# Moving the scaling of x from GpSimd and VectorE to ScalarE, and two tiles of products from GpSimd to VectorE, in a quantised feed-forward pass

### Which function is being tuned?

```python
def _act_fake_quant(x, clip_factor):
    scale = jax.nn.sigmoid(clip_factor) * jnp.max(jnp.abs(x)) / QMAX
    return jnp.clip(_ste_round(x / scale), -QMAX - 1.0, QMAX) * scale
...
xq = _act_fake_quant(x, clip_x[0])
gate = jnp.einsum('bsh,ih->bsi', xq, _weight_fake_quant(w_gate))
up = jnp.einsum('bsh,ih->bsi', xq, _weight_fake_quant(w_up))
h = _act_fake_quant(jax.nn.silu(gate) * up, clip_down[0])
```

### What does the change do?

GpSimd no longer scales x; ScalarE does it for all four row tiles, with one activation each (`x * rq + x_shift`, where `x_shift = -mean * rq` is precomputed), at the end of its turn, after tile 5. The products of tiles 0 and 3 move from GpSimd to VectorE, so ScalarE makes two copies of up in a turn and not four. Tiles 1 and 4 stay with GpSimd.

```diff
-POOL_TILES = (0, 1, 3, 4)
+POOL_TILES = (1, 4)
-SCALE_AFTER = 1
+SCALE_AFTER = FT - 1
...
             @block.gpsimd
-                def scale_x(b, first=False):
-                    if not first:
-                        pool.wait_ge(rounded.sem, rounded.at(b - 1, 2))
...
-                    pool.tensor_tensor(rows, x[:, tiles, :], mean_rstd[:, tiles, 0]..., ALU.subtract).then_inc(scaled.sem, 1)
-                    pool.wait_ge(scaled.sem, scaled.at(b, 1))
-                    pool.tensor_tensor(rows, rows, rq[:, tiles]..., ALU.mult).then_inc(scaled.sem, 1)
...
                         multiply(b, n, first)
-                        if n == SCALE_AFTER and b + 2 < B:
-                            scale_x(b + 2)
...
-                scale_x(0, first=True)
-                scale_x(1)
...
             @block.vector
                 def round_x(b):
-                    if b:
-                        dve.wait_ge(rounded.sem, rounded.at(b - 1, 2))
...
-                    for t in range(POOL_ROWS, TT):
-                        n = b * TT + t
-                        dve.tensor_scalar(xs[:, t, :], x[:, n, :], mean_rstd[:, n, 0:1], rq[:, n:n + 1], ALU.subtract, ALU.mult)\
-                           .then_inc(dve_scaled.sem, 1)
-                    dve.wait_ge(dve_scaled.sem, dve_scaled.at(b + 1, 0))
-                    dve.wait_ge(scaled.sem, scaled.at(b, 2))
+                    dve.wait_ge(scaled.sem, scaled.at(b, 1))
...
             @block.scalar
+                def scale_x(b):
+                    if b:
+                        act.wait_ge(rounded.sem, rounded.at(b - 1, 2))
+                    if b == OWN:
+                        act.wait_ge(own_rq.sem, 2)
+                    for t in range(TT):
+                        n = b * TT + t
+                        last = act.activation(xs[:, t, :], x[:, n, :], ACT.Identity, bias=x_shift[:, n:n + 1], scale=rq[:, n:n + 1])
+                    last.then_inc(scaled.sem, 1)
...
+                        if i == SCALE_AFTER and b + 2 < B:
+                            scale_x(b + 2)
                         if i == COPY_AFTER and not last:
                             copy_xqt(b + 1)
...
                 act.activation(gate[:, 0, 0:1], ones[:, 0:1], ACT.Silu)
+                scale_x(0)
+                scale_x(1)
                 copy_xqt(0)
```

More of the change, by code:

```diff
@@ L60 @@
 PRODUCTS = 3
-POOL_ROWS = 2
-SCALE_AFTER = 1
+SCALE_AFTER = FT - 1
 ROUND_AHEAD = 1
@@ L1285, in quantised_ffn @@
         rq = sb("rq", [P, NX])
+        x_shift = sb("x_shift", [P, NX])
         peak_all = sb("peak_all", [P, 2])
         peak_turned, level_done = sem("peak_turned"), sem("level_done")
-        setup_quantised(nc, g, sw, sd, level, rq, peak_all, peak_turned, level_done)
+        setup_quantised(nc, g, sw, sd, level, rq, x_shift, peak_all, peak_turned, level_done)
         with ExitStack() as inner:
@@ L1302, in quantised_ffn @@
             hmax = sb("hmax", [P, FT * B])
-            scaled, dve_scaled = sem("scaled", 2), sem("dve_scaled", TT - POOL_ROWS)
+            scaled = sem("scaled")
             rounded = sem("rounded", 2)
@@ L1343, in _ @@
             def _(pool):
-                def scale_x(b, first=False):
-                    if not first:
-                        pool.wait_ge(rounded.sem, rounded.at(b - 1, 2))
[L1349 to L1353, removed]
-                    pool.wait_ge(scaled.sem, scaled.at(b, 1))
-                    pool.tensor_tensor(rows, rows, rq[:, tiles].unsqueeze(2).broadcast_to([P, POOL_ROWS, D]), ALU.mult)\
-                        .then_inc(scaled.sem, 1)
                 def multiply(b, n, first=False):
@@ L1382, in round_x @@
                 def round_x(b):
-                    if b:
-                        dve.wait_ge(rounded.sem, rounded.at(b - 1, 2))
-                    if b == OWN:
-                        dve.wait_ge(own_rq.sem, 1)
-                    for t in range(POOL_ROWS, TT):
-                        n = b * TT + t
-                        dve.tensor_scalar(xs[:, t, :], x[:, n, :], mean_rstd[:, n, 0:1], rq[:, n:n + 1], ALU.subtract, ALU.mult)\
-                           .then_inc(dve_scaled.sem, 1)
-                    dve.wait_ge(dve_scaled.sem, dve_scaled.at(b + 1, 0))
-                    dve.wait_ge(scaled.sem, scaled.at(b, 2))
+                    dve.wait_ge(scaled.sem, scaled.at(b, 1))
                     dve.tensor_scalar(xs[:, :, :], xs[:, :, :], ROUND, ROUND + QMAX, ALU.add, ALU.min).then_inc(rounded.sem, 1)
@@ L1405, in multiply @@
                     dve.wait_ge(silu_done.sem, silu_done.at(b, i + 1))
+                    if b:
+                        dve.wait_ge(hmax_done.sem, hmax_done.at(b - 1, i + 1))
                     dve.scalar_tensor_tensor(h[0:n, i, :], pb[3 + 2 * (i % PRODUCTS)][0:n, :], sw[0:n, 1, i:i + 1],
@@ L1420, in turn @@
                            .then_inc(own_rq.sem, 1)
+                        dve.wait_ge(own_rq.sem, 1)
+                        dve.scalar_tensor_tensor(x_shift[:, own_tiles], mean_rstd[:, own_tiles, 0], -1.0, rq[:, own_tiles],
+                                                 ALU.mult, ALU.mult).then_inc(own_rq.sem, 1)
                     for i in range(FT):
@@ L1591, in level_steps, with setup_quantised @@
     dve.wait_ge(level_done.sem, 3 * n + 3)
-def setup_quantised(nc, g, sw, sd, level, rq, peak_all, peak_turned, level_done):
+def setup_quantised(nc, g, sw, sd, level, rq, x_shift, peak_all, peak_turned, level_done):
     ident, ones, pb, mean_rstd = (g[k] for k in ("ident", "ones", "banks", "mean_rstd"))
@@ L1606, in setup_quantised @@
         diag_done = sem("diag_done")
-        sd_done = sem("sd_done")
+        sd_done, rq_done = sem("sd_done"), sem("rq_done")
         block = ctx.enter_context(nc.Block())
@@ L1617, in _ @@
             others = at(0, OWN * TT)
-            dve.tensor_scalar(rq[:, others], mean_rstd[:, others, 1], level[:, 0, 1:2], None, ALU.mult)
+            dve.tensor_scalar(rq[:, others], mean_rstd[:, others, 1], level[:, 0, 1:2], None, ALU.mult).then_inc(rq_done, 1)
+            dve.wait_ge(rq_done, 1)
+            dve.scalar_tensor_tensor(x_shift[:, others], mean_rstd[:, others, 0], -1.0, rq[:, others], ALU.mult, ALU.mult)
             dve.wait_ge(sd_done, 1)
```

### What did one profiled run look like?

One profiled execution on the slowest core, in us unless ns is written; L12 is line 12 of the kernel. 1 busy time (PEld: TensorE's weight loads), 2 busy tenths in 40 slices (PEclk: granted clock), 3 DMA queues, 4 the chain that ended last, 5 costly groups with the idle time before them and its releaser, 6 DMA issues. The chain is left out here.

```text
span 730.4 us, 9313 instructions; the slowest of 8 cores (725.9 to 730.4 us)
## 1 busy us (share of the span) xinstructions
PE 562.1 (77%) x3356; PEld 294.9 (40%) x3356; DVE 488.6 (67%) x990; ACT 252.7 (35%) x422; POOL 255.4 (35%) x265
## 2 busy tenths in 40 slices
PE   4596989898699899997762777748368999565695
PEld 4343454545346364644341333324222332433363
DVE  2504766895977959696987688877853570653672
ACT  0102535252152525353431677632202344120121
POOL 0200326244080716261822677616001263210351
PEclk9787999998899989998885799868856999789698
DMA  6511201103020101010000741000691000000000
GB/s 202 163 67 31 69 1 32 57 1 127 0 87 1 59 1 59 3 57 2 1 0 20 219 127 30 0 1 1 110 135 15 1 2 1 1 0 0 1 0 30
DMA packets 19781, 31.28 MB, mean 43 GB/s; under 512 B 4293, under 2 KB 12942, under 8 KB 19606
## 3 DMA queue, kind: packets, MB, share of 16 engines
q1 hardware_dynamic: 19734, 30.68, 15.8%
HBM read 28.00 MB, written 2.90 MB: 42 GB/s over the span
## 5 line engine op out<-in xcount | busy, mean ns | idle before, releaser
L445 POOL TENSOR_SCALAR_AFFINE_SELECT pt<-pt 128x1024 f32<-128x1024 f32 x64 | 70.7, 1127 | 165.0 <-ACT pt L529 165.0
L529 ACT ACTIVATE pt<-psum 128x1024 f32<-128x1024 f32 x64 | 62.1, 1022 | 57.1 <-PE psum L686 57.1
L896 DVE TENSOR_REDUCE top<-psum 128x8 f32<-128x264 f32 (+1 forms) x64 | 50.3, 827 | 44.2 <-PE psum L659 44.1
L622 PE MATMUL psum<-wckv,xt 128*128 128x512 f32 x128 | 69.4, 681 | 0.8 <-ACT xt L501 0.8
L1842 POOL TENSOR_SCALAR_AFFINE_SELECT d_pt<-d_pt 128x128 f32<-128x128 f32 (+1 forms) x48 | 23.1, 487 | 87.7 <-ACT d_pt L1915 87.6
L708 PE MATMUL psum<-pt,v 128*32 128x512 f32 x256 | 36.7, 647 | 14.2 <-POOL pt L445 11.3
L622 PEld LDWEIGHTS psum<-wckv,xt 128*128 128x128 f32 x128 | 38.1, 314 | 22.2 <-issue 13.3
L2161 DVE TENSOR_REDUCE d_top<-psum 128x1 f32<-128x384 f32 (+3 forms) x44 | 27.4, 641 | 26.8 <-PE psum L1978 26.2
L1365 POOL TENSOR_TENSOR h<-up,gate 128x512 f32<-128x512 f32 x32 | 41.1, 1302 | 9.9 <-ACT up L1495 9.3
L2015 PE MATMUL psum<-d_pt,d_v 128*32 128x512 f32 (+3 forms) x128 | 43.7, 451 | 0.9 <-ACT d_nd L1872 0.5
L2017 PE MATMUL psum<-d_pt,pick 128*32 128x512 f32 (+3 forms) x128 | 43.8, 452 | 0.0
(11 more groups left out here) (346 smaller groups left out, 1188.6 us busy)
## 6 DMA issues: line engine op xcount, KB each, us to landing
xin<-in_x SPq DMA_DIRECT2D x8, 512.0 KB, 6.2
ctx_t<-in_ctx_t SPq DMA_DIRECT2D x8, 512.0 KB, 4.7
xres<-in_x_mirrored SPq DMA_DIRECT2D x8, 512.0 KB, 3.8
parts_dram<-d_part SPq DMA_DIRECT2D x2, 768.0 KB, 7.6
d_qs<-parts_dram SPq DMA_DIRECT2D x12, 128.0 KB, 6.8
d_ks<-parts_dram SPq DMA_DIRECT2D x12, 128.0 KB, 7.5
rot<-in_rot SPq DMA_DIRECT2D x1, 1024.0 KB, 10.7
raw_weight<-in_l0f_down SPq DMA_DIRECT2D x1, 704.0 KB, 7.1
```

Source lines behind the costliest of these rows:

```text
L445: pool.affine_select(out=p, in_=p, pattern=[[0, 2], [1, S]], compare_op=ALU.is_ge, fill=0.0, base=1, channel_multiplier=-CF).then_inc(mask ...
L529: act.activation(pt[:, n % 2, 2 * i:2 * i + 2, :], quad[:, 2 * i:2 * i + 2, :], ACT.Exp, scale=D ** -0.5)\
L622: last = pe.matmul(KV[:, :], xt[:, k, i:i + CF * (NC - 1) + 1:CF], wckv[:, i, k, :], start=i == 0 and k == 0, stop=i == CF - 1 and k == KT ...
L896: last = dve.tensor_reduce(top[:, t, :, 2 * f:2 * f + 2], quad[:, :, OFF[t]:OFF[t] + 2 * nk].rearrange("p r (e k) -> p r e k", e=2), AX.X, ...
```

### What were the times without the change?

| what | value |
|---|---|
| time, median of 3 | 731.9 us |
| profiled execution, its time / span of its slowest core | 732.11 us / 730.4 us |
| first product of the pass on TensorE starts | 406.19 us |
| reduction over all maxima at the end of the pass (L1436) starts | 480.40 us |
| busy in the whole span: PE, DVE, ACT, POOL | 77%, 67%, 35%, 35% |
| product on VectorE (L1406, 128x512), mean | 745 ns |
| product on GpSimd (L1365), mean | 1302 ns |
| copy of up on ScalarE (L1495), mean | 699 ns |
| largest of a tile on VectorE (L1412), mean | 676 ns |
| pass begins: x of batch 0 scaled by GpSimd (L1352, L1355) | 400.30 to 402.45 us |

### Did it help?

Run time stayed within half a per cent, down by 0.4%.

With the change the kernel took 728.7 us (median of 26 runs) against 731.64 us for the kernel before in the same comparison: ratio 0.996, 95% interval 0.9942 to 0.9977, so 2.9 us or 0.4% faster. The profiled execution took 728.7 us; the span of its slowest core is 727.0 us. In some executions of any of these kernels the cores of one die show a lower granted clock and a longer time; ratios and their intervals are formed without such executions.

The account below looks back on a forecast made before the run. The prediction took a VectorE-GpSimd ring to pace the turns before, and nearly full VectorE and ScalarE, handing over in order, after: 731.9 - 5.3 (turns) + 2.0 (beginning) = 728.6 us, range 724.5 to 732.5.

Parts of the forecast that it names:

- The ring: Pass for the maximum of h: waits between VectorE and GpSimd, 9.0 us around, pace the turn; the change takes scaling out.
- The sum for VectorE: VectorE's load per turn: 7.85 us busy, less 1.68 us of scaling, plus two products of 0.745 us: 7.7 us.
- Which engine paces: Turn of the pass: VectorE and ScalarE nearly full at 7.7 us each, handing over in order, so 8.6 us a turn.
- late gate of tile 0: In each turn TensorE idles behind it; if four activations delay it more, turn 9.4 us, time 735 us; slower: chance 0.10.
- allowance for a handover: Turn put at 8.6 us, not 7.7, because ScalarE and VectorE hand gate and h to each other in order.
- The saving over the turns: Eight turns of the pass, 74.2 us before, at 8.6 us each after: 5.3 us saved.
- The beginning: Start of the pass: ScalarE scales batch 0 behind its table load and batch 1 before the copy: first product 2 us later.
- What follows: Behind the pass: nothing changes, and the pass's end gates all that follows.

### Why was the prediction right in its time and not in its steps?

The forecast was 728.6 us (724.5 to 732.5), faster; measured were 728.7 us. That the two agree to 0.1 us is luck: the pass gave a third less than forecast, and a part that was taken as fixed made up for it.

**The main cause.** Before the change a ring of waits between VectorE and GpSimd set the turn at 9.0 us: VectorE's rounding released GpSimd's scaling, that GpSimd's products, those VectorE's last maxima, and those its own scaling and the next rounding. Two turns in which TensorE's granted clock was 0.83 and 0.84 took 9.62 and 10.18 us. Moving two products a turn from GpSimd to VectorE is what made the kernel faster: with that move alone it took 726.1 us against 731.75 us, with turns of 8.28 us. Moving the scaling to ScalarE, alone, gave 732.4 us: turns of 8.97 us on a nearly full ScalarE, and a start 1.95 us later. On top of the products it costs: 728.7 us for both, and a pass of 78.31 us against 75.44, 1.93 us of the difference by the later start.

**The ring.** The forecast read the ring from the trace before and said that it would vanish. Both bear out: with either half of the change alone an engine is full or nearly so (VectorE with 8.21 of 8.28 us, ScalarE with 8.71 of 8.97).

**The sum for VectorE.** It was forecast at 7.7 us a turn, and as a sum of VectorE's own work that is nearly right: 7.51 us. It put at nothing that VectorE also stands still inside its operations. Before the change the two operations of its scaling took 1.68 us together, which the forecast read as work, but 0.96 us of it was VectorE standing still beside GpSimd's products; without them, in the kernel with the products moved alone, the same two took 0.72 us. The standstill did not go with the scaling. In the changed kernel ScalarE makes the copy of up of tile 1 just when VectorE starts to round, GpSimd's product starts with it, and the second rounding takes 1.65 us and not 0.69: again 0.96 us. So taking the scaling off VectorE was worth 0.76 us of its turn and not 1.68. With GpSimd's product held behind the roundings, and six gate buffers in place of three, the turn fell from 8.47 to 7.68 us and the time to 722.4 us; six gate buffers alone left the turn at 8.47.

**Which engine paces.** The step that failed: from 7.7 us the turn was put at 8.6 us, on the ground that ScalarE and VectorE hand gate and h to each other and TensorE idles behind a late gate of tile 0. The regular turn is 8.47 us, but no handover sets it. VectorE is busy 8.44 us of it, and the gate of tile 0 is ready before VectorE comes to it (436.86 against 437.45 us). TensorE waits 1.40 us for VectorE's product of tile 0, not for the gate; before the change, too, its longest wait of the turn, 1.97 us, was for VectorE's rounding. That 8.6 came out so near is luck, as the allowance for a handover happened to be the size of the standstill. The sum is 7.51 us of VectorE's own work and 0.96 us of standstill; with half of ScalarE's scaling left out it was 7.51 and 0.46.

**The saving over the turns.** Forecast 5.3 us (eight turns of 8.6 us against 74.2 us are 5.4); measured 4.49 us in seven turns, less 0.26 us in the first batch: 4.23 us. The clock may have a part in it: four turns before had granted clocks of 0.83 to 0.90 and took 9.10 to 10.18 us, the same four after had 1.00 and took 8.46 to 8.60 us. How much of the difference is the clock's wasn't separated.

**The beginning.** Forecast 2.0 us later, measured 1.94, for the reasons given: 1.0 us since ScalarE scales batch 0 behind its table load, 0.9 us by scaling batch 1 ahead of the copy.

**What follows.** That nothing behind the pass changes held for the program and not for its time. The pass gave 2.28 us (forecast 3.3), what follows 1.38 us in the mean of the cores; without the second, which was not forecast, the number would have been missed by a microsecond. The second isn't the denser pass's doing: with the end of the pass delayed by 2.1 us, the three cores that began what follows as late as before took the old 247.9 us for it. Its length goes with TensorE's granted clock 20 to 30 us behind the first work of what follows: 0.83 and 248.0 us before, 1.00 and 244.4 to 247.1 us on seven cores after, 0.66 and 249.0 us on the eighth. Why the clock falls so isn't shown.

### What carries over to other kernels?

Before an operation's duration is counted as work to be moved, look whether another engine's operation lies beside it: the same instruction at 0.36 and at 0.84 us in two kernels (means of a pair) was a wait inside the operation, and no idle time in the trace shows it. Run each half of a two-part change alone; here one half gave 5.6 us and the other took 2.6 back. When a reordering makes an engine full, check what its neighbour now starts at the same moment: holding GpSimd's product back by 1.6 us, with six gate buffers, was worth 6.3 us, 5.3 us of it in the pass. And compare stage by stage: here the stage that was changed gave 2.28 us and a part that wasn't touched moved by 1.38.

### What did the runs show of the hardware that was not expected?

- In the turns read, VectorE's roundings (one tensor and constants, SBUF to SBUF) and GpSimd's product of two tensors in SBUF did not run at once: beside each other they took 1.65 and 1.85 us, apart 0.69 and 1.27 us. GpSimd's product beside VectorE's maxima kept its 1.27 us. The Trainium skill, "SBUF — State Buffer", section "Who interferes with whom", describes a port pair that both engines share under an exclusive lock, which tensor_scalar takes in its two-port mode and tensor_reduce does not; the traces agree, with these numbers.
- Who stands still goes with the head start in the trace, and it may change between two roundings in a row: with GpSimd 0.05 us ahead the first rounding took its 0.67 us and the second stood still for 0.96 us, while with GpSimd 0.8 us ahead the first stood still for 0.46 us and the second not at all.
- The part behind the pass, the same program, took 244.4 to 249.0 us on eight cores of one execution, in steps, with TensorE's granted clock in the same 10 us at 1.00 on seven of them and at 0.66 on the one with 249.0. In another execution three cores with equal time from the start of the pass agreed to 0.02 us. Cores with equal times up to there could still differ (244.4 and 246.8 to 247.1 us), so the time alone doesn't fix it; what does is left open.
